# W2 in halves on two hardware queues, and VectorE's sums moved ahead of the turning of later tiles

**Trace summary.** One profiled execution on the slowest core, in us unless ns is written; L12 is line 12 of the kernel. 1 busy time (PEld: TensorE's weight loads), 2 busy tenths in 40 slices (PEclk: granted clock), 3 DMA queues, 4 the chain that ended last, 5 costly groups with the idle time before them and its releaser, 6 DMA issues.

```text
span 64.5 us, 1334 instructions
## 1 busy us (share of the span) xinstructions
PE 57.8 (90%) x452; PEld 54.2 (84%) x452; DVE 51.7 (80%) x125; ACT 38.1 (59%) x84; POOL 22.9 (36%) x46
## 2 busy tenths in 40 slices
PE   2999995999999999999999999999999999999000
PEld 0336994999999999999999999999999999899000
DVE  3750979999992999999973999299998788878930
ACT  0530068399994688898841699779976861221200
POOL 4343000750222022112222200598504557646630
PEclk9999999999999999999999999999999999999999
DMA  0899999999999999500000000000000000340704
GB/s 0 262 254 314 280 282 306 368 362 367 322 344 369 365 369 361 177 13 15 0 0 0 0 0 0 0 0 0 10 0 0 0 0 9 72 81 0 173 15 95
DMA packets 9419, 9.01 MB, mean 140 GB/s; under 512 B 1144, under 2 KB 9380, under 8 KB 9412
## 3 DMA queue, kind: packets, MB, share of 16 engines
q1 hardware_dynamic: 4676, 4.55, 23.4%
q10 hardware_dynamic: 4480, 4.17, 21.6%
q0 software_dynamic: 256, 0.21, 1.2%
HBM read 8.22 MB, written 0.69 MB: 138 GB/s over the span
## 4 chain that ended last, share of the span: by engine, by line
PE 39%; DVE 17%; DMA 15%; ACT 11%; POOL 7%; issue 6%; POOLq 1%; ACTq 0%; DVEq 0%
PE bank L597 32%; DMA w_sb<-in_L_gnn_W_dram 10%; PE bank L585 7%; ACT low_out L310 6%; POOL v_even L286 5%; DMA x_sb<-in_x_dram 5%; DVE stats L476 4%; ACT std L362 4%; DVE y_sb L471 3%; DVE moments L480 3%; DVE low_sum L437 3%; DVE rstd L451 2%; DVE u_sb L432 2%; POOL y_sb L290 1%; POOL out_dram L293 1%
## 5 line engine op out<-in xcount | busy, mean ns | idle before, releaser
L597 PE MATMUL bank<-v_even,a_t 128*128 128x256 f32 x242 | 31.8, 286 | 0.0
L597 PEld LDWEIGHTS bank<-v_even,a_t 128*128 128x128 f32 x242 | 29.9, 191 | 0.1
L407 DVE STREAM_TRANSPOSE a_turned<-a_nat 128x768 f32<-128x768 f32 (+1 forms) x22 | 18.5, 881 | 1.2 <-DMA a_nat<-in_adj_dram 1.2
L303 ACT ACTIVATE a_t<-a_turned 128x768 fp32r<-128x768 f32 (+1 forms) x22 | 16.2, 784 | 3.7 <-DVE a_turned L407 3.6
L597 PE MATMUL bank<-v_odd,a_t 128*128 128x256 f32 x121 | 16.6, 285 | 0.0
L597 PEld LDWEIGHTS bank<-v_odd,a_t 128*128 128x128 f32 x121 | 15.3, 192 | 0.0
L286 POOL TENSOR_TENSOR v_odd<-u_sb,v_odd 128x128 fp32r<-128x128 f32 x11 | 5.1, 466 | 17.9 <-ACT v_odd L344 17.9
L432 DVE TENSOR_REDUCE u_sb<-bank 128x128 f32<-128x256 f32 x22 | 8.7, 406 | 2.5 <-PE bank L597 1.4
L310 ACT ACTIVATE low_out<-a_nat 128x704 bf16<-128x704 uint16 x12 | 9.4, 782 | 0.2
L290 POOL TENSOR_SCALAR y_sb<-y_sb,moments,rstd 128x128 f32<-128x128 f32 x9 | 7.2, 797 | 6.2 <-DVE rstd L451 6.2
L437 DVE TENSOR_REDUCE low_sum<-a_nat 128x1 f32<-128x704 uint16 x10 | 8.4, 874 | 0.0
(11 more groups left out here) (35 smaller groups left out, 35.3 us busy)
## 6 DMA issues: line engine op xcount, KB each, us to landing
a_nat<-in_adj_dram SPq DMA_DIRECT2D x18, 176.0 KB, 9.3
a_nat<-in_adj_dram ACTq DMA_DIRECT2D x9, 176.0 KB, 8.7
a_nat<-in_adj_dram ACTq DMA_DIRECT2D x9, 149.0 KB, 9.2
a_nat<-in_adj_dram SPq DMA_DIRECT2D x4, 132.0 KB, 11.6
x_sb<-in_x_dram SPq DMA_DIRECT2D x2, 176.0 KB, 3.4
a_nat<-in_adj_dram ACTq DMA_DIRECT2D x2, 132.0 KB, 8.3
out_dram<-y_sb SPq DMA_DIRECT2D x4, 64.0 KB, 1.7
out_dram<-y_sb ACTq DMA_DIRECT2D x4, 64.0 KB, 1.9
```

The lines of the kernel that those rows point to most:

```text
L303: nc.scalar.activation(a_t[:, t, a:b, :], a_turned[:, t % NT, a:b, :], ACT.Copy).then_inc(at_ready, 1)
L407: nc.vector.transpose(a_turned[:, t % NT, a:b, :].rearrange("p s (h r) -> p h s r", r=Q), a_nat[:, t, :, a * Q:b * Q].rearrange("p h (s c) ...
L597: mm = nc.tensor.matmul(ps, a_t[:, t, s, :], v[p][:, s, :, :].rearrange("p h f -> p (h f)"), start=(p == 2 and s == 0), stop=(s == T - 1), ...
```

**Timings so far.**

- median of three runs: 66.3 us (65.87 to 66.36)
- profiled execution, its own time: 66.31 us
- its span in the profile: 64.5 us
- TensorE matmuls busy: 57.8 us (90%)
- VectorE busy: 51.7 us (80%)
- ScalarE busy: 38.1 us (59%)
- GpSimd busy: 22.9 us (36%)
- granted TensorE clock, mean: 1.0

**Task.**

```python
# x: (1354, 128) f32, adj: (1354, 1354) f32 of zeros and ones, W1, W2, W3: (128, 128) f32
A2 = A @ A
A3 = A2 @ A
f1 = A @ x @ W1
f2 = A2 @ x @ W2
f3 = A3 @ x @ W3
out = layernorm(x + (f1 + f2 + f3) / 3.0, axis=-1, eps=1e-5)
```

**Modification.** W2 is loaded as two halves of 32 KB, one from SyncE's queue and one from ScalarE's, behind W3 and ahead of `adj`; GpSimd loads W1 alone and waits for one x transfer less. VectorE turns tiles 3 and 4 behind sums 0 and 1 as before, but tile 5 behind sum 3 (it was sum 2), tile 6 behind sum 4, and so on; ScalarE's copies and splits follow the same order, and its later loads of `adj` move with the copies. FILL[4] goes from 7 to 12 pairs, and from t = 4 on the fill may also use factor t - 1, where it stopped at factor t - 2.

```diff
+        NEAR = 4
-        FILL = {2: 3, 3: 5, 4: 7, 5: 8, 6: 8, 7: 6, 8: 6, 9: 6}
+        FILL = {2: 3, 3: 5, 4: 12, 5: 8, 6: 8, 7: 6, 8: 6, 9: 6}
...
-            for i in range(OPEN):
-                more = min(t - 1 - begun[i], left) if i <= t < T - 1 else 0
-                if more > 0:
-                    order.append((T + i, begun[i], begun[i] + more))
-                    begun[i] += more
-                    left -= more
+            for end in ((t - 1, t) if t >= NEAR else (t - 1,)):
+                for i in range(OPEN):
+                    more = min(end - begun[i], left) if i <= t < T - 1 else 0
+                    if more > 0:
+                        order.append((T + i, begun[i], begun[i] + more))
+                        begun[i] += more
+                        left -= more
...   sync
+            sp.dma_start(w_sb[0:F // 2, 1, :], w2[0:F // 2, :]).then_inc(w2_in, 16)
...   gpsimd
             pool.wait_ge(x_in[0], 16)
-            pool.dma_start(w_sb[:, 1, :], w2).then_inc(w2_in, 16)
-            pool.wait_ge(x_in[1], 16)
             pool.dma_start(w_sb[:, 0, :], w1).then_inc(w1_in, 16)
...   scalar
             act.dma_start(w_sb[F // 2:, 2, :], w3[F // 2:, :]).then_inc(w3_in, 16)
+            act.dma_start(w_sb[F // 2:, 1, :], w2[F // 2:, :]).then_inc(w2_in, 16)
...
-                if n + LEAD < T:
+                tile = n + LEAD if n < NEAR - 1 else n + LEAD - 1 if n >= NEAR else T
+                if tile < T:
                     for k in range(len(HALVES)):
-                        store_part(n + LEAD, k)
-                    if n + LEAD + AHEAD_RIGHT < T:
-                        load_right(n + LEAD + AHEAD_RIGHT, 0)
-                        load_right(n + LEAD + AHEAD_RIGHT, 1)
+                        store_part(tile, k)
+                    if tile + AHEAD_RIGHT < T:
+                        load_right(tile + AHEAD_RIGHT, 0)
+                        load_right(tile + AHEAD_RIGHT, 1)
                 high(n)
...   vector
                 add_up(n)
-                if n + LEAD + 1 < T:
-                    turn_a(n + LEAD + 1)
+                tile = n + LEAD + 1 if n < NEAR - 2 else n + LEAD if n >= NEAR - 1 else T
+                if tile < T:
+                    turn_a(tile)
...   tensor
-            pe.wait_ge(w2_in, 16)
+            pe.wait_ge(w2_in, 32)
```

**Estimate beforehand.** TensorE was taken to bound the kernel up to the first product's end, a chain of waits behind sum 10 after it; 0.75 us gained less 0.6 for five pairs left 0.15, giving 66.1 us, range 65.4 to 66.6.

**After the run.** Run time went up by 1.3%.

| | before | changed |
|---|---|---|
| median of 20 runs each | 66.19 us (65.38 to 66.54) | 66.88 us (66.45 to 68.09) |
| ratio of medians, 95% interval | | 1.0128 (1.0095 to 1.016) |
| profiled execution, its own time | 66.31 us | 66.66 us |
| its span | 64.5 us | 64.8 us |

The changed kernel is slower by 1.3%. Measured twice more, beside the kernel before each time, it came out less so: 1.0033 (1.0001 to 1.0064) and 1.0020 (0.9992 to 1.0048). Ratios leave out executions that lie over 1.5% above the fastest of their kernel: of the changed kernel two of 20 in the table's measurement (67.79 and 68.09 us), four of twelve in the second (67.44 to 67.81 us, where the kernel before had none above 66.84) and none of twelve in the third.

The account below looks back on a forecast made before the run.

Parts of the forecast that it names:

- TensorE goes on 0.7 to 0.85 us earlier: Before the first product: W2, issued right behind W3, lands before 9.9 us, removing TensorE's 0.72 us idle until 10.62.
- That start reaches sum 10 whole, so 0.75 - 0.60 leaves 0.15 us of gain: First product up to sum 10: earlier start less five added pairs brings sum 10 0.15 us earlier, perhaps 0.25.
- Five pairs cost 0.12 us each, 0.6 together: FILL[4], ahead of the first product's tile 10: five more pairs at 12.35 / 103 = 0.12 us each delay it 0.6.
- Behind sum 10 everything moves rigidly, and TensorE only waits longer for low parts: From sum 10 to the end: ScalarE, GpSimd and VectorE set the pace; TensorE's five fewer pairs there gain nothing.
- The new order of sums and turnings costs nothing: VectorE around tile 5: sum 3 fits into its 1.2 us wait for adj; later tiles keep their pace.
- The way to the other side, a later tile 5 of adj: Load queues: extra 32 KB and issue on each delay adj's tile 5 some 0.5 us; about 66.7 us; slower 0.11.

**Why the prediction was wrong.**

The main cause of the slowdown: the change puts five more pairs (matmuls of 0.12 us each) of the second product in front of sum 10, the first product's last sum, and everything behind that sum follows it rigidly; and the earlier W2, which should have paid for them, brings next to nothing. With five pairs taken out again at tile 9 and nothing else altered, the changed kernel went from 1.0020 to 0.9958 of the kernel before, side by side. With W2 loaded as before, the new order with these pairs measured 1.0074, and 0.9991 without them. The earlier W2 alone measured 1.0021 (0.9983 to 1.0060); where the pairs are out it is worth 0.2 us by the ratios, not clear of noise (0.9991 to 0.9958, intervals that overlap), and not the 0.75 that the prediction set. The two causes overlap: with the pairs taken out at tile 4 instead, where the change had put them, the kernel measured 1.0028 against 1.0033 with them, no difference, because with W2 early tile 5 of adj comes so late that TensorE would mostly wait there without them. That last reason is read from single traces; no run separates it.

Point by point:

- *TensorE goes on 0.7 to 0.85 us earlier.* Right: 9.80 instead of 10.62 us.
- *That start reaches sum 10 whole, so 0.75 - 0.60 leaves 0.15 us of gain.* This step failed, by the size of its first term: 0.21 us in the first trace of the changed kernel, and not 0.75. In that trace 0.61 of the 0.82 us are gone by tile 4: 0.12 us until tile 0 can start (1.92 us behind the opening matmuls, 1.80 before), 0.21 in tile 0, 0.08 at tile 2 and 0.20 at tile 3, whose second-product pairs need the low part of sum 1. TensorE's waiting for W2 had covered work that runs beside it: splitting x W3 and turning tile 0, which now end later and not earlier, as ScalarE has one more issue ahead of its first copy (8.82 us, 8.15 before). That issue is not all: with two of ScalarE's issues moved behind the copy it started at 7.57 us, but VectorE then waited 0.43 us for adj's tile 0, TensorE's tile 0 took as long (1.76 us), and the ratio was 1.0085. What each costs by itself was not isolated. The size varies: in the six traces with W2 early that no long issue of ScalarE disturbs, TensorE went on 0.82 to 1.40 us earlier than before, and its tile 4 started only 0.20 to 0.76 earlier. The prediction checked TensorE's idle time before W2 landed and not how soon the next things it needs would be there. So 0.21 gained and 0.60 spent on the five pairs: sum 10 came 0.39 us later (35.92 against 35.53), and the profiled time rose by 0.35.
- *Five pairs cost 0.12 us each, 0.6 together.* Right: tile 4 to tile 5 took 2.76 us instead of 2.16. In the measured times it came to 0.4 to 0.5 us where the pairs were taken out at tile 9 or W2 came as before, and to 0.1 at tile 4 with W2 early.
- *Behind sum 10 everything moves rigidly, and TensorE only waits longer for low parts.* Right: span minus the start of sum 10 is 28.9 to 29.1 us in eleven traces of eight kernels, and TensorE waited 0.47 us more at the third product.
- *The new order of sums and turnings costs nothing.* Right, as far as measured: 0.9991 with the pairs taken out and W2 as before (0.9969 to 1.0014).
- *The way to the other side, a later tile 5 of adj.* The prediction named it with 66.7 us and gave slower 0.11; it should have had more. It came near the measured 66.88 us, but in the traced execution of the changed kernel TensorE did not wait for tile 5. Adj did come later: with W2 early the first 12 us moved 227 to 242 GB/s and 250 to 253 with W2 late, adj's tile 1 had landed at 12.07 to 12.82 us against 11.55 to 11.76, and three of the eight traces with W2 early turned tile 5 of adj at 20.89 to 21.46 us, where before it was 20.55. In the two where it came at 21.2 or later, TensorE waited for tile 5 (0.83 us in a kernel with only W2 changed, which measured 1.0021 in all, and 0.37 in a later trace of the changed kernel). The lag is more than W2 itself: 15 GB/s less over 12 us, as in the first pair of traces, is 180 KB, and W2 has 64 KB and was loaded in that stretch before, too. The Trainium skill, "DMA: Bandwidth & Descriptors", section "Issuing engines are not separate DMA queues", says that transfers started by different engines interleave on the same 16 DMA engines and that spreading them saves only issue time. The traces agree in that W2 on two other queues, ahead of adj, came earlier and adj's tile 1 later, by 0.3 us or more. Why the rate falls is not shown; the changed kernel moves 128 packets more (9,547 against 9,419), which was not tried apart.

What stays open is the size of the first measurement. Its 1.0128 is 0.85 us, and the same kernel measured 1.0033 and 1.0020 later, the last with an interval that includes 1. The traced pair of the first measurement accounts for 0.35 us. Executions with a late tile 5 (67.13 us with its turning at 21.46) or with one issue that holds ScalarE for 1.6 us or more (67.24 us, in two other kernels with W2 early) would lift a median if they were frequent, but no trace was taken that shows how frequent they are.

**What to carry to other kernels.**

Before counting an engine's wait as gain, follow the next two or three things it needs after that wait: if they are not ready earlier too, the wait comes back one stage later. Here TensorE went on 0.82 us earlier and had 0.21 of it left four tiles later. Work that fills an engine's gaps is free behind the event on which the end hangs; in front of it, it costs its full length even if the total work is the same, unless the engine would have waited there anyway. Here both were seen: five pairs moved from in front of sum 10 to behind it at tile 9 turned 1.0020 into 0.9958 (0.9922 to 0.9994), the same five taken out at tile 4 changed nothing.

**What the runs showed of the hardware that was not expected.**

A transfer issue for adj on ScalarE's queue took 0.45 us in the median of the kernel before (0.32 to 0.76), but in two of the eight traces with W2 early one of them, the twentieth for adj, took 1.60 and 1.67 us. ScalarE could not split sum 1 in that time, and TensorE waited 1.10 and 1.14 us for the low part behind it. The same issue in the kernel before, at 17.52 us, took 0.45. Long issues are not special to the early W2: on SyncE's queue the longest issue for adj took 1.38 us in the kernel before, where no computing engine stood behind it. What made them long was not isolated.
